# One fused transformer block pair: gathered rows are added at a batch's end and normed in the next; in the last stage one activation moves ahead of a rounding

## The chip, the cores and the metric

The kernel runs on 1 core of one Trainium2 chip. The metric is the device time of one execution in microseconds (us).

## What is computed

Two layers over x of 32 x 100 rows of 512, each a cross attention and a feed-forward part, all with residual adds and tanh gates:

```python
x = x + tanh(g_xattn[0]) * L0_xattn(layernorm(x), ctx)   # a scan over the context, averaged, as a summary row
x = x + tanh(g_ffn[0])   * L0_ffn(layernorm(x))          # mixture of 16 experts, top 2 of each row, and a shared one
x = x + tanh(g_xattn[1]) * L1_xattn(layernorm(x), ctx)   # attention over 361 context rows and the 100 new ones
x = x + tanh(g_ffn[1])   * L1_ffn(layernorm(x))          # block-wise fp8 (e4m3, blocks of 32) gate, up and down
```

The change touches two of these. In L1_xattn the context rows are keys and values as they are, without a projection; q, new keys and new values are projections of the normed rows. Before that attention the output of L0_ffn has to be put together: each row adds its two experts' rows, each with its weight. In L1_ffn the rows, the weights and the hidden rows go through quantize and dequantize:

```python
gate = q(x) @ q(gate_w).T;  up = q(x) @ q(up_w).T
h = silu(gate) * up
out = q(h) @ q(down_w).T      # q: per 32 elements, scale = max|.|/448, round to fp8, times scale
```

## The kernel before

One program of five stages, one after the other: `summary_phase`, `route_phase`, `expert_phase`, `attention_phase`, `mx_phase`. All matmuls of float32 data are three bf16 matmuls of a high and a low half (`PAIRS`): ScalarE writes the high half (`..._hi`), VectorE or GpSimd subtracts it and writes the low half (`..._lo`). Each engine has an instruction stream of its own, written out by hand, with semaphores between them; each stream runs strictly in its order. SyncE (SP) issues the DMAs, but for the gathers, which GpSimd (POOL) issues.

**Attention** (lines 1358 to 1882). 32 batches of 100 rows in groups of NB = 4; `part(t, ...)` of each engine handles group t, batch b = 4t + i, with buffers k = i % 2. TensorE, in batch b: `attend(b-1)` (L1817), `score(b)` (L1831), `output(b-1)` (L1844), `turn_prob(b)` (L1855), `turn_rows(b+4)` (L1773), `new_values(b+1)` (L1799), and after the fourth batch `project(t+1)` (L1787), the queries and new keys of the next group's 400 rows. In front of this runs the preparation of rows: batch n = b + AHEAD with AHEAD = 5. Its steps are

- SP: `load_xin` loads two expert places and two weights of each row (`apick`, L1448) and the row itself (`xin`, L1449);
- POOL: `fetch` waits for these and for the adds of the batch before (there is one buffer `fetched`), then issues two indirect DMAs (L1553), one for each expert;
- DVE: `gathered` adds the two fetched rows to `xin` (L1657), which sets `x2_done`; `moments` takes mean and variance (L1663, L1665);
- POOL: `norm` turns the variance into 1/sqrt (L458, L460);
- DVE: `norm` writes the normed rows `axn` (L1672), which sets `xn_done`; TensorE transposes them in `turn_rows`;
- SP: `send_x2` stores the added rows to HBM (L1455), `sent` waits until they are there.

On SP, batch b is: `turn_keys(b+1)` (three DMA transposes of the context's high and low halves into `KT`, L1477, each after its piece of `values`, the first also after `score(b)`), `load_xin(b+6)`, `load_ctx(b+3)` (L1466, L1468: 512 KB and 210 KB), the store of the finished rows `x3` of batch b-1 (L1512), `send_x2(b+5)`, and the load of `xres` (L1519) once x3 is out. On POOL it is `values(b+1)` (three subtractions, L1542), `norm(b+5)`, `fetch(b+6)`. On DVE, with the softmax steps between, see the diff. `attend(b)` waits for the low half of the turned probabilities (`pT_lo`, L1744 and L1746), `project` for `rows_lo` (L1677), and its third piece on for `project_lo` (L1685), which frees its two banks in turn.

**Last stage** (lines 1885 to 2151). 25 tiles of 128 rows; the hidden width of 2048 goes in two halves j and each half in two pieces v. TensorE, in tile t: `gate_up(t, 0, 0)`, `gate_up(t, 0, 1)` (L2124, 24 matmuls each, gate then up), `down(t-1, 0)` (L2136, 24), `gate_up(t, 1, 0)`, `gate_up(t, 1, 1)`, `down(t-1, 1)`. A piece's banks come free with DVE's `gated` of the piece two before it (`h_done`). ScalarE: `silu` (L2039) of each piece, `hidden_hi` (L2035), `rows_hi` (L2029). DVE: `gated` (L2076, silu times up), `add` (L2093, the residual), `rows(t+1)` (norm and rounding of the next tile's rows; it waits for POOL's root at L2065), and `quantized` (seven instructions by lines 93 to 111 and L2086). POOL: `hidden` is two multiplications and subtractions of a half's 1024 columns (L2005, then, when ScalarE's `hidden_hi` is done, L2008), and `rows` the root (L458, L460) and L1995. SP transposes the halves (L1936, L1946, L1949) and moves rows (L1927, L1954).

Of the kernel before, what the change touches and what calls it, by code (L numbers as in the profile page):

```python
# [14 lines left out]
B, S, D = 32, 100, 512  # L15
# [35 lines left out]
def apart(eng):  # L51


    eng.nop(nofuse=True)
# [22 lines left out]
def later(t, n):  # L77

    return not isinstance(t, int) or t >= n
# [383 lines left out]
def last_of(t, count):  # L463
    return isinstance(t, int) and t == count - 1
# [893 lines left out]
def attention_phase(nc, g, ctx, xs_d, pick_d, eout_d, x2_d, x3_d):  # L1358
# [6 lines left out]
    NB = 4  # L1365
# [6 lines left out]
    AHEAD = NB + 1  # L1372
    with ExitStack() as es:
# [44 lines left out]
        def normed(t, i, more=0):  # L1418

            ahead, place = divmod(i + AHEAD + more, NB)  # L1420
            return not (isinstance(t, int) and t + ahead >= GR)
# [4 lines left out]
        def inside(b, n):  # L1426
            return not isinstance(b, int) or b < n
# [14 lines left out]
        with nc.Block() as block:  # L1442
            @block.sync
            def _(sp):
                def load_xin(n, k):
                    row, picks = rows_of(n, k)
                    signal = rows_in(n, k)[0]
                    sp.dma_start(picks[:, :], pick_d[bass.ds(n * S, S), :]).then_inc(signal, 16)  # L1448
                    sp.dma_start(row, xs_d[bass.ds(n * S, S), :]).then_inc(signal, 16)  # L1449

                def send_x2(n, k):
                    sp.wait_ge(xn_done, n + 1)
                    apart(sp)
                    signal = x2_out[k] if beyond(n, NB) or n < 2 else lead_out[n - 2]
                    sp.dma_start(x2_d[bass.ds(n * S, S), :], rows_of(n, k)[0]).then_inc(signal, 16)  # L1455

                def sent(n, k):
                    if beyond(n, NB):
                        sp.wait_ge(x2_out[k], dma_count(n - 2, k))
                        apart(sp)  # L1460
                    else:
                        sp.wait_ge(x2_out[k] if n < 2 else lead_out[n - 2], 16)

                def load_ctx(b, k):
                    row = ctx[bass.ds(b, 1), :, :].rearrange("a t d -> (a t) d")
                    sp.dma_start(crow[k][:, 0:2, :], row[0:256, :].rearrange("(c p) d -> p c d", p=P)  # L1466
                                 ).then_inc(crow_in[k], 16)
                    sp.dma_start(crow[k][0:LAST, 2, :], row[256:CTX, :]).then_inc(crow_in[k], 16)  # L1468

                def turn_keys(b, k):  # L1470
                    if beyond(b, 1):
                        sp.wait_ge(s_ps, b)
                        apart(sp)
                    for r, (t0, rows) in enumerate(KR):
                        sp.wait_ge(v_lo, b * 3 + r + 1)
                        apart(sp)
                        sp.dma_start_transpose(  # L1477
                            KT[:, :, :, t0:t0 + rows].rearrange("p h c s -> p (h c) s"),
                            V[k][0:rows, r, :, :].rearrange("p h d -> p (h d)")).then_inc(kT_in, 16)

                for n in range(NB):
                    load_xin(n, n % 2)
                load_ctx(0, 0)
                for n in range(2):
                    send_x2(n, n)
                for n in range(2):
                    sent(n, n)
                    load_xin(n + NB, n)
                turn_keys(0, 0)
                load_ctx(2, 0)  # L1490
                for n in range(2, NB):
                    send_x2(n, n % 2)
                for n in range(2, NB):
                    sent(n, n % 2)
                load_ctx(1, 1)
                sp.dma_start(xres[:, :], x2_d[0:S, :]).then_inc(xres_in, 16)
                send_x2(NB, 0)

                def part(t, _):
                    for i in range(NB):  # L1500
                        b, k = t * NB + i, i % 2
                        if not (last_of(t, GR) and i == NB - 1):
                            turn_keys(b + 1, 1 - k)
                        if inside(b + AHEAD + 1, B):
                            sent(b + AHEAD - 1, k)
                            load_xin(b + AHEAD + 1, k)
                        if inside(b + 3, B):
                            load_ctx(b + 3, 1 - k)
                        if beyond(b, 1):
                            sp.wait_ge(x3_done, b)  # L1510
                            apart(sp)
                            sp.dma_start(x3_d[bass.ds(b * S - S, S), :], xres[:, :]).then_inc(x3_out, 16)  # L1512
                        if normed(t, i):
                            send_x2(b + AHEAD, 1 - k)
                        if beyond(b, 1):
                            sp.wait_ge(x3_out, b * 16)
                            apart(sp)
                            sent(b, k)
                            sp.dma_start(xres[:, :], x2_d[bass.ds(b * S, S), :]).then_inc(xres_in, 16)  # L1519
                repeat(sp, Steps(sp, None), GR, part, tail=2)  # L1520
                sp.wait_ge(x3_done, B)
                sp.dma_start(x3_d[B * S - S:B * S, :], xres[:, :]).then_inc(x3_out, 16)
                sp.wait_ge(x3_out, B * 16)
# [120 lines left out]
            def _(dve):  # L1644
# [17 lines left out]
                def moments(n, k):  # L1662
                    st.did(dve.bn_stats(stats[:, k, :], rows_of(n, k)[0]))  # L1663
                    st.settle(alone=True)
                    dve.bn_aggr(mv[:, k, :], stats[:, k, :]).then_inc(stat_done, 1)  # L1665
# [61 lines left out]
                def part(t, u):  # L1727
                    for i in range(NB):
                        b, k = t * NB + i, i % 2
                        if beyond(b, 1):  # L1730
                            attended_lo(b - 1)
                        dve.wait_ge(s_ps, b + 1)
                        if beyond(b, 2):
                            dve.wait_ge(exp_done, b - 1)
                        st.did(dve.tensor_reduce(nmax[:, k:k + 1], bank[0][0:S, 0:KEYS], axis=AX.X, op=ALU.max,
                                                 negate=True))
                        st.settle()
                        dve.tensor_scalar(nmax[:, k:k + 1], nmax[:, k:k + 1], SCALE, None, ALU.mult
                                          ).then_inc(nmax_done, 1)
                        if normed(t, i):  # L1740
                            gathered(b + AHEAD, 1 - k)
                        inverse(b, k)
                        dve.wait_ge(pT_hi, b + 1)
                        dve.tensor_tensor(pT[:, LO, 0:2, :].rearrange("p c s -> p (c s)"), bank[7][:, 0:2 * S],  # L1744
                                          pT[:, HI, 0:2, :].rearrange("p c s -> p (c s)"), ALU.subtract)
                        dve.tensor_tensor(pT[0:LAST, LO, 2:4, :].rearrange("p c s -> p (c s)"),  # L1746
                                          bank[7][0:LAST, 2 * S:4 * S],
                                          pT[0:LAST, HI, 2:4, :].rearrange("p c s -> p (c s)"),
                                          ALU.subtract).then_inc(pT_lo, 1)
                        if not last_of(t, GR):  # L1750
                            rows_lo(b + NB, 1 - u, i)
                        if beyond(b, 1):
                            add(b - 1, 1 - k)
                        if normed(t, i):
                            moments(b + AHEAD, 1 - k)
                        if not (last_of(t, GR) and i == NB - 1):
                            new_values_lo(b + 1, 1 - k)
                        if normed(t, i):
                            norm(b + AHEAD, 1 - k)
                        if i == NB - 1 and not last_of(t, GR):  # L1760
                            project_lo(t + 1)
                repeat(dve, st, GR, part, unroll=2, tail=2)
# [122 lines left out]
def mx_phase(nc, g, x3_d, out_f):  # L1885
# [5 lines left out]
    with ExitStack() as es:  # L1891
# [31 lines left out]
        with nc.Block() as block:  # L1923
# [100 lines left out]
            def _(act):  # L2024
# [15 lines left out]
                rows_hi(0, 0)  # L2040

                def part(t, k):
                    if later(t, 1):
                        hidden_hi(t - 1, 1)
                    silu(t, 0, 0)
                    silu(t, 0, 1)
                    if not last_of(t, NT):
                        rows_hi(t + 1, 1 - k)
                    silu(t, 1, 0)
                    hidden_hi(t, 0)  # L2050
                    silu(t, 1, 1)
# [127 lines left out]
```

## Time and profile before

| | before |
|---|---|
| median of 3 runs | 2279.23 us (2273.35 to 2280.06) |
| the profiled execution | 2282.14 us, span 2280.4 us |
| busy, share of the span: PE | 87% |
| DVE / POOL / ACT | 64% / 35% / 25% |
| attention stage in the span | about 928 to 1447 us |
| last stage in the span | 1451 us to the end |

The profiler records one execution. PE is TensorE, PEld its weight loads, DVE VectorE, ACT ScalarE, POOL GpSimd, SP SyncE. A row of the timeline has the start in us, the duration in us, the engine, the line, the operation, output<-inputs, and in brackets how long the engine had been idle before it and what it waited for; the duration of rows that are merged (x12) is from the first start to the last end, and ends of matmuls are modelled, so that start to start is the better measure for them. "issue" stands where nothing that the profile shows was waited for.

### The profile page before, as it was taken

What the parts mean: (1) busy time and instruction counts of PE and PEld (TensorE: products, weight loads), DVE (VectorE), ACT (ScalarE), POOL (GpSimd) and SP (SyncE); (2) the same over time, 40 slices, a digit from 0 to 9 for tenths busy, and PEclk for the clock granted to TensorE, in tenths of its full rate; (3) what the DMA queues carried; (4) which work ended last, traced back from release to release, by engine and by line L of the source; (5) the groups of instructions that cost most, each with busy time, mean ns of one, the idle gap of its engine ahead of it and who ended that gap; (6) DMA issues with size and microseconds to landing.
All of it is one profiled execution on the core that took longest, in us unless ns stands there. A gap on an engine that the chain in (4) does not pass through costs nothing. (4 is left out here: it accounts for less than half of the span.)

```text
span 2280.4 us, 35910 instructions
## 1 busy us (share of the span) xinstructions
PE 1992.1 (87%) x12303; PEld 1120.2 (49%) x12303; DVE 1457.7 (64%) x2430; ACT 572.3 (25%) x1085; POOL 802.0 (35%) x632
## 2 busy tenths in 40 slices
PE   6862898899789993999988899599999999999998
PEld 1221445645467772666656666344444444444443
DVE  8967667774268884444545443377676777767774
ACT  1112122312156662323223233111111111111111
POOL 4545433343022234333334342033333333333332
PEclk9995899999999996999999999899999999999999
DMA  8737231312177774656567665223232232223322
GB/s 275 245 119 243 92 139 66 109 64 71 46 246 254 257 248 123 162 151 163 149 179 166 153 156 128 63 47 74 64 68 65 61 74 64 64 62 67 73 56 56
DMA packets 363336, 282.85 MB, mean 124 GB/s; under 512 B 249766, under 2 KB 274342, under 8 KB 363248
## 3 DMA queue, kind: packets, MB, share of 16 engines
q1 hardware_dynamic: 353104, 260.12, 41.9%
q0 software_dynamic: 10144, 21.53, 3.1%
q8 instruction: 59, 0.97, 0.2%
q14 instruction: 29, 0.24, 0.0%
HBM read 166.68 MB, written 62.70 MB: 101 GB/s over the span
## 5 line engine op out<-in xcount | busy, mean ns | idle before, releaser
L2124 PE MATMUL bank<-gateT,xqT 128*128 128x512 bf16 x1200 | 277.4, 381 | 37.1 <-DMA xqT<-mxb 20.4
L2124 PE MATMUL bank<-upT,xqT 128*128 128x512 bf16 x1200 | 275.4, 379 | 0.0
L2136 PE MATMUL bank<-downT,mhT 128*128 128x512 bf16 x1200 | 269.3, 382 | 6.6 <-DMA mhT<-hb 6.6
L2124 PEld LDWEIGHTS bank<-gateT,xqT 128*128 128x128 bf16 x1200 | 115.5, 98 | 186.7 <-DVE hraw L2076 26.0
L2005 POOL TENSOR_TENSOR hq<-hr,hscale 128x1024 f32<-128x1024 f32 x50 | 95.6, 1911 | 288.3 <-DVE hr L2086 288.3
L2136 PEld LDWEIGHTS bank<-downT,mhT 128*128 128x128 bf16 x1200 | 117.6, 98 | 150.4 <-DMA mhT<-hb 7.1
L2124 PEld LDWEIGHTS bank<-upT,xqT 128*128 128x128 bf16 x1200 | 117.2, 98 | 141.8
L2076 DVE TENSOR_TENSOR hraw<-mact,bank 128x512 f32<-128x512 f32 x100 | 68.4, 684 | 179.5 <-ACT mact L2039 179.5
L2035 ACT ACTIVATE hb<-hq 128x1024 bf16<-128x1024 f32 x50 | 52.8, 1057 | 439.5 <-POOL hq L2005 439.5
L1542 POOL TENSOR_TENSOR V<-arow,V 128x512 bf16<-128x512 f32 (+1 forms) x96 | 110.0, 1175 | 144.0 <-ACT V L1600 143.4
L1787 PE MATMUL bank<-xgT,wT 128*128 128x400 bf16 x768 | 140.6, 348 | 18.5 <-DVE xgT L1677 12.7
L1330 PE MATMUL bank<-xsT,gu 128*128 128x256 bf16 (+1 forms) x1152 | 131.0, 276 | 0.9 <-DVE xsT L1254 0.8
L2008 POOL TENSOR_TENSOR hb<-hq,hb 128x1024 bf16<-128x1024 f32 x50 | 106.7, 2133 | 61.0 <-ACT hb L2035 61.0
L1330 PEld LDWEIGHTS bank<-xsT,gu 128*128 128x128 bf16 (+1 forms) x1152 | 117.1, 107 | 17.4 <-issue 6.3
L942 PE MATMUL bank<-xT,gs 128*128 128x384 bf16 (+3 forms) x720 | 114.4, 311 | 9.8 <-DVE hs L770 8.8
L1787 PEld LDWEIGHTS bank<-xgT,wT 128*128 128x128 bf16 x768 | 77.4, 101 | 81.8 <-issue 29.0
L1657 DVE SCALAR_TENSOR_TENSOR xin<-fetched,apick,xin 100x512 f32<-100x512 f32 x58 | 50.2, 865 | 103.3 <-DMA fetched<-eout_d,apick 102.0
L942 PE MATMUL bank<-xT,us 128*128 128x384 bf16 (+3 forms) x720 | 111.4, 306 | 0.0
L958 PE MATMUL bank<-ds_,hsT 128*128 128x512 bf16 (+1 forms) x450 | 106.8, 390 | 0.0
L1817 PE MATMUL bank<-pT,V 128*128 128x100 bf16 (+1 forms) x1152 | 78.2, 220 | 28.1 <-DVE pT L1746 16.3
L396 PE MATMUL bank<-crow,wcol 128*4 128x512 f32 (+1 forms) x192 | 92.5, 634 | 11.5 <-DVE wcol L332 11.5
L942 PEld LDWEIGHTS bank<-xT,gs 128*128 128x128 bf16 (+1 forms) x720 | 71.3, 102 | 48.0 <-issue 15.0
(255 smaller groups left out, 3507.2 us busy)
## 6 DMA issues: line engine op xcount, KB each, us to landing
crow<-in_ctx SPq DMA_DIRECT2D x32, 512.0 KB, 4.7
arow<-in_ctx SPq DMA_DIRECT2D x32, 512.0 KB, 4.1
gu_raw<-in_L_ffn_w_gate SPq DMA_DIRECT2D x16, 704.0 KB
gu_raw<-in_L_ffn_w_up SPq DMA_DIRECT2D x16, 704.0 KB, 6.2
slots_d<-zeros SPq DMA_DIRECT2D x4, 2048.0 KB
xs<-slots_d SPq DMA_DIRECT2D x16, 512.0 KB, 4.2
down_raw<-in_L_ffn_w_down SPq DMA_DIRECT2D x16, 512.0 KB, 4.5
eout_d<-eo SPq DMA_DIRECT2D x32, 256.0 KB, 2.1
```

The costliest lines, as they stand in the source:

```text
L396: ins = pe.matmul(bank[0][0:4, :], wcol[0:rows, r, m, :], crow[m][0:rows, r, :], start=m == 0 and r == 0, stop=m == 3 and r == 2)
L942: ins = pe.matmul(bank[2 * (q % 2) + v][0:rows_, 0:tn * P].rearrange("r (t q) -> r t q", q=P), w_[:, w, c, i0:i0 + rows_], xT[:, t0:t0 + t ...
L958: ins = pe.matmul(bank[4 + j % 3][:, :], hT[0:rows_, a, c, j * P:(j + 1) * P], ds_[0:rows_, w, c, :], start=n == 0, stop=n == 17)
L1330: ins = pe.matmul(bank[(k + m) % 2][0:rows, u * CAP:(u + 1) * CAP], gu[k][:, w, u, c, i0:i0 + rows], xsT[k][:, a, c, :], start=n == 0, sto ...
L1542: pool.tensor_tensor(V[k][0:rows, r, LO, :], crow[k][0:rows, r, :], V[k][0:rows, r, HI, :], ALU.subtract).then_inc(v_lo, 1)
L1787: ins = pe.matmul(bank[4 + q % 2][:, 0:NB * S], wT[:, h, c, w, (q % DC) * P:(q % DC + 1) * P], xgT[u][:, a, c, :], start=n == 0, stop=n == 11)
L1817: ins = pe.matmul(bank[1][:, c * S:(c + 1) * S], keys, pT[0:rows, a, r, :], start=n == 0, stop=n == 11)
L2005: pool.tensor_tensor(blocks(hq[j][:, :]), blocks(hr[:, :]), wide(hscale[:, :], MXB), ALU.mult).then_inc(hdq_done, 1)
L2008: pool.tensor_tensor(hb[j][:, LO, :], hq[j][:, :], hb[j][:, HI, :], ALU.subtract).then_inc(hq_lo, 1)
L2076: dve.tensor_tensor(hraw[:, v * D:(v + 1) * D], act_g[v][:, :], bank[2 + v][:, :], ALU.mult).then_inc(h_done, 1)
L2124: ins = pe.matmul(bank[2 * u + v][:, :], xqT[k][:, a, c, :], w[:, h, c, i0:i0 + D], start=n == 0, stop=n == 11)
L2136: ins = pe.matmul(bank[6 + k][:, :].rearrange("p (r q) -> p r q", r=4), hT[j][:, a, c, :], downT[:, h, 2 * j + c // 4:16:4, c % 4, :], sta ...
```

## The change

In the attention stage, on DVE, `gathered` and `moments` of batch b+5 go to the end of batch b, behind `new_values_lo`, and `norm` of that batch goes into batch b+1, where `gathered` had been (so batch b now norms b+4). On SP, `send_x2` waits for the adds (`x2_done`) instead of the norm and moves to the head of the following batch; `load_xin` moves behind `load_ctx` and the store of x3 and waits for the norm (`xn_done`) too. In the last stage, on ScalarE, `silu(t, 0, 0)` goes ahead of `hidden_hi(t-1, 1)`. What each instruction computes stays the same.

```diff
                 def send_x2(n, k):
-                    sp.wait_ge(xn_done, n + 1)
+                    sp.wait_ge(x2_done, n + 1)
                     apart(sp)
...
                 for n in range(2):
                     sent(n, n)
+                    sp.wait_ge(xn_done, n + 1)
                     load_xin(n + NB, n)
...
                 for n in range(2, NB):
                     sent(n, n % 2)
+                sp.wait_ge(xn_done, NB)
                 load_ctx(1, 1)
...
                         b, k = t * NB + i, i % 2
+                        if beyond(b, 1) and inside(b + AHEAD - 1, B):
+                            send_x2(b + AHEAD - 1, k)
                         if not (last_of(t, GR) and i == NB - 1):
                             turn_keys(b + 1, 1 - k)
-                        if inside(b + AHEAD + 1, B):
-                            sent(b + AHEAD - 1, k)
-                            load_xin(b + AHEAD + 1, k)
                         if inside(b + 3, B):
                             load_ctx(b + 3, 1 - k)
                         if beyond(b, 1):
                             sp.wait_ge(x3_done, b)
                             apart(sp)
                             sp.dma_start(x3_d[bass.ds(b * S - S, S), :], xres[:, :]).then_inc(x3_out, 16)
-                        if normed(t, i):
-                            send_x2(b + AHEAD, 1 - k)
+                        if inside(b + AHEAD + 1, B):
+                            sent(b + AHEAD - 1, k)
+                            sp.wait_ge(xn_done, b + AHEAD)
+                            apart(sp)
+                            load_xin(b + AHEAD + 1, k)
...
-                        if normed(t, i):
-                            gathered(b + AHEAD, 1 - k)
+                        if inside(b + AHEAD - 1, B) and beyond(b, 1):
+                            norm(b + AHEAD - 1, k)
                         inverse(b, k)
...
                             add(b - 1, 1 - k)
-                        if normed(t, i):
-                            moments(b + AHEAD, 1 - k)
                         if not (last_of(t, GR) and i == NB - 1):
                             new_values_lo(b + 1, 1 - k)
                         if normed(t, i):
-                            norm(b + AHEAD, 1 - k)
+                            gathered(b + AHEAD, 1 - k)
+                            moments(b + AHEAD, 1 - k)
                         if i == NB - 1 and not last_of(t, GR):
                             project_lo(t + 1)
...
                 def part(t, k):
+                    silu(t, 0, 0)
                     if later(t, 1):
                         hidden_hi(t - 1, 1)
-                    silu(t, 0, 0)
                     silu(t, 0, 1)
```

## Rows read from the trace of the kernel before

**Rows 1.** Waits over the attention stage (who waited for whom: us, times, longest).

```profile
DVE xin L1657 <- DMA fetched<-eout_d,apick: 86.1, 21, 6.8
```

**Rows 2.** Busy time by stretch: groups two and seven of the attention stage.

```profile
1061.46:1129.22 67.76, 61.74 (x514) 42.92 (x512) 32.92 (x68) 21.41 (x48) 25.75 (x28) 0.95 0.62 162
...
1337.01:1399.98 62.97, 59.91 (x513) 42.29 (x512) 30.16 (x63) 21.41 (x48) 20.88 (x22) 0.97 0.62 151
```

**Rows 3.** Timeline of the group that starts at 1061.46.

```profile
1061.46 0.57 PE L1817 MATMUL bank<-pT,V 128*128 128x100 bf16 x9
...
1067.21 2.51 DVE L1657 SCALAR_TENSOR_TENSOR xin<-fetched,apick,xin 100x512 f32<-100x512 f32 x2
...
1071.39 0.29 SPq L1449 DMA_DIRECT2D xin<-xs_d  x1
...
1071.90 0.57 PE L1817 MATMUL bank<-pT,V 128*128 128x100 bf16 x9
...
1072.73 0.69 DVE L1690 TENSOR_TENSOR Vn<-bank,Vn 100x512 bf16<-100x512 f32 x1
...
1075.46 1.17 POOL L1553 DMA_INDIRECT fetched<-eout_d,apick  x1 [1.68 <-issue]
...
1081.56 1.54 DVE L1657 SCALAR_TENSOR_TENSOR xin<-fetched,apick,xin 100x512 f32<-100x512 f32 x2 [4.09 <-DMA fetched<-eout_d,apick]
...
1082.10 1.24 SPq L1477 DMA_TRANSPOSE KT<-V  x1
...
1084.20 0.29 SPq L1449 DMA_DIRECT2D xin<-xs_d  x1
...
1084.45 0.65 PE L1817 MATMUL bank<-pT,V 128*128 128x100 bf16 x9 [1.95 <-DVE pT L1746]
...
1088.14 2.04 PE L1831 MATMUL bank<-KT,qT 128*100 128x361 bf16 x12
...
1088.33 1.18 POOL L1553 DMA_INDIRECT fetched<-eout_d,apick  x1 [1.16 <-DMA xin<-xs_d]
...
1111.29 18.09 PE L1787 MATMUL bank<-xgT,wT 128*128 128x400 bf16 x96 [3.00 <-DVE xgT L1677]
```

**Rows 4.** Timeline, where `score` waited for the turned keys.

```profile
1231.52 5.78 SPq L1477 DMA_TRANSPOSE KT<-V  x3
...
1239.09 2.04 PE L1831 MATMUL bank<-KT,qT 128*100 128x361 bf16 x12 [0.52 <-DMA KT<-V]
```

**Rows 5.** Chain that ended last: the last stage's first load (start, us, what).

```profile
1450.97 2.71 DMA mxin<-x_d
```

**Rows 6.** View of line 1466 (`load_ctx`), its landing times.

```profile
DMA to landing us min/median/max: 3.9/4.1/5.8
```

**Rows 7.** DMA issues from 1061 to 1132 us: times, KB, median us to landing.

```profile
arow<-in_ctx SPq DMA_DIRECT2D x4, 512.0 KB, 4.2
```

**Rows 8.** Busy time by stretch: one tile of the last stage.

```profile
1920.78:1952.60 31.82, 31.21 (x146) 13.95 (x144) 23.15 (x34) 4.68 (x7) 11.12 (x9) 1.00 0.30 66
```

**Rows 9.** Timeline of that tile's beginning and of its wait.

```profile
1912.04 2.75 PE L2124 MATMUL bank<-gateT,xqT 128*128 128x512 bf16 x12
...
1917.22 5.34 PE L2136 MATMUL bank<-downT,mhT 128*128 128x512 bf16 x24
...
1918.52 1.06 ACT L2039 ACTIVATE mact<-bank 128x512 f32<-128x512 f32 x2
1918.69 2.14 POOL L2008 TENSOR_TENSOR hb<-hq,hb 128x1024 bf16<-128x1024 f32 x1 [1.25 <-ACT hb L2035]
1919.13 0.69 DVE L2076 TENSOR_TENSOR hraw<-mact,bank 128x512 f32<-128x512 f32 x1 [3.68 <-ACT mact L2039]
...
1921.92 0.22 POOL L458 TENSOR_SCALAR mrstd<-mmv 128x1 f32<-128x1 f32 x1 [1.09 <-DVE mmv L2063]
...
1922.83 0.55 DVE L2065 TENSOR_SCALAR mxn<-mxin,mmv,mrstd 128x512 f32<-128x512 f32 x1 [1.07 <-POOL mrstd L460]
...
1928.35 2.77 PE L2124 MATMUL bank<-gateT,xqT 128*128 128x512 bf16 x12 [0.61 <-DVE hraw L2076]
```

## The prediction, made before the changed kernel had run

> **What bounds the kernel now.** I read the busy shares by slice first, then the waits, then the timeline, once for a group of four batches of the attention stage and once for a row tile of the last stage. The change touches nothing else.
>
> In the attention stage (928 to 1447 us) TensorE is the busiest engine, but a group of four batches takes 67.76 us where its matmuls, run back to back, need about 57.9 [rows 2]: 10.44 us for a batch without a wait (the first to the second `attend` [rows 3]) times four, and some 16.2 for `project`. The waits name the first culprit: VectorE stood 86.1 us before the adds of `gathered`, because the gathered rows had not landed [rows 1]. The adds stand ahead of `inverse` and the pT subtraction, so TensorE waits too: 1.95 us before the third `attend` and 3.00 before `project` [rows 3]. After the 1.95 us the clock falls to its lower level: that `attend` takes 3.69 us, start to start with the next `score`, for about 2.15 (1.5 more).
>
> Why are the rows late? The timeline shows a loop through three queues [rows 3]. SyncE issues the last key transpose (1082.10), then picks, rows (1084.20, 2.1 later), then context. GpSimd starts the gather at 1088.33, 4.13 after the rows' issue (4.07 one batch earlier); behind the gather on its in-order queue stand the three subtractions of `values`, and SyncE's next key transposes wait for these. From gather start to last transpose: 1075.46 to 1082.10, 6.64. So 6.64 + 2.1 + 4.1 = 12.85 us a turn; 1075.46 to 1088.33 is 12.87. The second to fourth batches run at the pace of this loop, and it doesn't pass through VectorE.
>
> In the last stage (1451 us to the end) TensorE's clock is full and its busy share near 98%, yet a tile takes 31.82 us [rows 8] where 24 matmuls start over 5.18 us [rows 9], so that 144 need 31.10. The missing 0.7 is one wait a tile: the second half's `gate_up(t, 1, 1)` waits for `gated(t, 0, 1)`, which stands behind `rows(t+1)` on VectorE (0.61 idle by the row, a little more start to start) [rows 9].
>
> **Part one, the last stage.** `silu(t, 0, 0)` could start when its matmuls end, near 1912.1, where those of the next piece begin, but stands behind `hidden_hi`, which waits for GpSimd, and starts at 1918.52 [rows 9]. After the change VectorE's `gated(t, 0, 0)` follows its `quantized` at once: its idle of 3.68 us goes. Not all arrives. `rows(t+1)` needs a reciprocal root from GpSimd, which is in the second half of `hidden` until 1918.69 + 2.14 = 1920.83; today it starts the root at 1921.92 after 1.09 idle, and it can start no sooner than 1920.9. So the chain to `gated(t, 0, 1)` shortens by 1.0 us, not 3.7. The present loop closes without TensorE (`gated(t,0,1)`, quantize, GpSimd, ScalarE, GpSimd again, root, `rows`): 31.82 becomes 30.8, below TensorE's 31.10. What is late next is TensorE itself: the gain is 0.72 a tile. Tile 0 has no `hidden_hi` ahead, tile 1's root already starts right behind GpSimd's subtraction, and the last has no `rows` after it: 22 tiles, **-16 us**. `hidden_hi` costs nothing: at 1912.1 ScalarE is idle and done again 5 us before `hidden_hi` is ready. SyncE's `send` comes 3 us sooner and is out of `turn_hidden`'s way.
>
> **Part two, attention.** VectorE gets one 0.55 us `norm` in the place of two adds, so pT is never late; adds and moments (1.54 + 0.04 + 0.9 us) go behind `new_values_lo`. The price lies in the queues. Call the first `attend` of a group 0 (today 1061.46).
>
> SyncE now issues after the last key transpose: context (1.64 later), its rest, x3, then picks and rows, each 0.5 to 0.6 apart: rows at +3.84 instead of +2.1. Their landing is the unknown, no row of before has them behind 722 KB of context. Bounds: 2.71 us for a load with nothing ahead [rows 5], 5.8 for the slowest context load [rows 6]. I take 4.1: it is the measured 4.07 and 4.13, and the queue gives the same. Context's 512 KB land 4.2 after issue [rows 7], its 210 KB I put at as much after theirs, so today 922 KB are in some 5.4 us after the rows' issue; another 200 KB at the overall rate is 0.9 more, so that 1,122 KB (x3 and the rows last) would be in 6.3 after the first context issue: 1.64 + 6.3 = 7.9 = 3.84 + 4.1. The loop is 6.64 + 7.94 = 14.6 us, longer than 12.85.
>
> Turn by turn. The first gather cannot start before the moments moved to the batch's end and the root: `new_values_lo` starts at 11.3 [rows 3] and ends at 11.95, adds and moments 14.45, root 15.5 (about 1 us, as from GpSimd's start to `mxn` in [rows 9]), gather **16.0** (today 14.0). Last transpose 22.6. The keys land 3.1 later (last piece of the three issued near 1236.0, `score` released 1239.09 [rows 4]): third `score` at **25.7**, with TensorE idle from 23.1, and 1.4 of lower clock after it. Next gather 22.6 + 7.94 = 30.6, last transpose 37.2, fourth `score` **40.3**. Its batch takes 8.3 more plus 1.4 for the clock: `project` at **50.0** (today 49.83). Only two turns stand ahead of it where three did, which pays for the longer turns. In that batch the adds stand ahead of `project_lo`: 50.0 + 0.8 + 0.65 for new values, adds and moments until 54.0, first subtraction 54.6, third piece of `project` 0.5 late: next group at **66.9**, against 67.76. The gather of the fourth batch's rows (45.2 + 6.2 = 51.4) is just in time. Six such groups: 6 x -0.9 = -5. The seventh has no rows to gather in its last batch and takes 62.97 today [rows 2]; its `score` waits for keys stay: 50.0 + 16.3 = 66.3, +3.4. The eighth has no gathers. **Attention: -2 us**, from -12 (landing 2.7) to +31 (5.8: 1.5 more on the first gather, 1.7 on each later, 71.8 a group, 69.5 for the seventh). `attended_lo` now starts behind the moments at 14.4, ends near 15.0, when `output` wants it: 0 to 0.1.
>
> SyncE's new wait for `xn_done` costs nothing, since `norm` runs at 5.7; queued behind it are only rows and xres. x3 goes out before it, and the xres load leaves near +16, a batch before it is used. `send_x2` at a batch's head finds its adds done.
>
> The same group shows a contention: the two adds took 2.51 us while GpSimd ran `values`, and 1.54 alone [rows 3]. In the fourth batch `values` would end at 51.2 and the adds start at 51.4, too close to exclude an overlap of 1 us. The Trainium skill, "SBUF — State Buffer", section "Who interferes with whom", has it as a rule against this change: a VectorE instruction with two SBUF inputs contends with a GpSimd one that reads SBUF, and the one that comes second is blocked. The trace agrees in the 2.51.
>
> **Sum.** -16 - 2 = -18 us on the profiled 2282.14 (span 2280.4), 2.9 above the median of 2279.23: **2261 us** as a median.
>
> **The rivals.** (A, 0.10) *Slower: rows stuck behind context.* If they land 5.4 us or more after issue, two to three turns grow by 1.3 each and attention loses over 24 us: at 5.8, +31 - 16, 2294. For it: 512 and 210 KB and x3 now stand ahead; against it: the rate above, and that context itself takes 4.1 in the median [rows 6]. The skill's "DMA: Bandwidth & Descriptors", section "Queues, rings and completion order", has descriptors consumed in ring order on each DMA engine; this would hold the rows back until context is through, and no row of before shows that order here. (B, 0.09) The same at 4.7 to 5.4: +10 to +24, total near 2278, no change. (C, 0.08) *The last stage doesn't gain*: TensorE then waits for something a little behind `gated`, as the other waits on `h_done` would have it; -2 alone, 2277. Against it: the loop closes without TensorE. (D, 0.07) *Attention is set free*: were the keys never late, groups would take 59 to 60: 7 x -8 - 16, about 2210 to 2225. For it: 86 us of VectorE idle. Against it: the loop of rows 3. (E, 0.08) *Adds blocked by `values`*: +1 us of `project` in six groups, 2267.
>
> **How the numbers follow.** The forecast has 0.58: 2251 (landing 2.7) to 2270 (landing 4.6). The range of 2243 to 2284 leaves out D (0.07), the worse half of A (0.05) and some 0.08 for what I have not thought of. 0.3% is about what a measurement of this kernel can tell from no change, 6.8 us. Faster: forecast, D, E, 0.73; within: B and C, 0.17; slower: A, 0.10.
>
> **What would show it.** Last stage: TensorE's wait for `hraw` gone from tile 2 on, tiles of 31.1, VectorE idle before `mxn` instead of before `hraw`. Attention: VectorE's wait for `fetched` nearly gone; TensorE's waits for pT and xgT gone, and in their place 2 to 3 us before `score`, for KT, in the third and fourth batch; gathers 14.6 apart; GpSimd waiting for the rows. Wrong if the KT waits are absent (D), if rows land over 5 us after issue (A, B), or if tiles stay at 31.8 (C).

## The result: slower, although one half of the change did what it was forecast to do

| | before | changed |
|---|---|---|
| median, all runs | 2280.06 us (9 runs) | 2290.21 us (9 runs) |
| ratio, 95% interval | | 1.0046 (1.0031 to 1.0061) |
| profiled execution: span | 2280.4 us | 2287.4 us |
| attention, first matmul of `project` to first of the last stage | 558.4 us | 584.3 us |
| last stage, its first matmul to the end of the span | 813.5 us | 796.0 us |

The forecast was 2261, with 2243 to 2284 as its range. The last stage gave 17.5 us (16 had been forecast); attention lost 25.9 (a gain of 2 had been forecast).

**The last stage after.** A tile's beginning in the timeline, as in [rows 9], of a tile that starts at another time:

```profile
1947.40 5.34 PE L2139 MATMUL bank<-downT,mhT 128*128 128x512 bf16 x24
...
1958.59 0.69 DVE L2079 TENSOR_TENSOR hraw<-mact,bank 128x512 f32<-128x512 f32 x1 [2.16 <-ACT mact L2042]
...
1959.58 2.13 POOL L2011 TENSOR_TENSOR hb<-hq,hb 128x1024 bf16<-128x1024 f32 x1 [1.17 <-ACT hb L2038]
...
1961.68 0.22 POOL L458 TENSOR_SCALAR mrstd<-mmv 128x1 f32<-128x1 f32 x1
```

`gated(t, 0, 0)` now starts at 1958.59, ahead of GpSimd's subtraction (1959.58) and not behind it, and the root starts at 1961.68 without idle time, directly behind that subtraction (1959.58 + 2.13 = 1961.71), where it had 1.09 us [rows 9]. TensorE still waits for `hraw` in the first two tiles (2.07 and 1.50 us); from the third on it has no such wait, and its tiles are 31.1 us apart. The stretch view shows a later one (in [rows 8] 31.82 us, 31.21 of them busy):

```profile
1929.20:1960.20 31.00, 30.90 (x144) 14.04 (x144) 23.03 (x33) 4.92 (x7) 11.39 (x9) 1.00 0.31 68
```

**Attention after.** The same waits view as [rows 1], then the stretch view of the groups two and seven, as [rows 2]:

```profile
POOL fetched L1557 <- DMA xin<-xs_d: 120.8, 22, 7.6
...
PE bank L1834 <- DMA KT<-V: 50.2, 14, 4.4
...
DVE xin L1661 <- DMA fetched<-eout_d,apick: 12.8, 9, 5.4
```

```profile
1001.80:1073.00 71.20, 63.24 (x513) 43.99 (x512) 32.35 (x68) 21.44 (x48) 26.29 (x28) 0.90 0.60 154
...
1357.63:1424.99 67.36, 60.05 (x513) 42.03 (x512) 30.34 (x64) 21.43 (x48) 20.65 (x22) 0.97 0.63 143
```

VectorE's 86.1 us before the adds [rows 1] are down to 12.8, just as the change means it to be, and TensorE no longer waits for VectorE's half of pT. It waits for the keys instead, 14 times, twice in each of seven groups, 50.2 us in all; and GpSimd waits 120.8 us for the rows, which are the head of the chain. A group takes 71.2 us, at a lower mean clock than in [rows 2] (0.90 for 0.95). The chain, in the timeline of the group that begins at 1001.80:

```profile
1019.40 1.17 POOL L1557 DMA_INDIRECT fetched<-eout_d,apick  x1 [2.14 <-DMA xin<-xs_d]
...
1026.04 1.24 SPq L1477 DMA_TRANSPOSE KT<-V  x1
...
1027.49 0.43 SPq L1466 DMA_DIRECT2D arow<-in_ctx  x1
...
1028.71 0.31 SPq L1513 DMA_DIRECT2D x_d<-xres  x1
1029.06 3.86 PE L1834 MATMUL bank<-KT,qT 128*100 128x361 bf16 x12 [4.08 <-DMA KT<-V]
...
1029.91 0.29 SPq L1449 DMA_DIRECT2D xin<-xs_d  x1
...
1034.84 1.42 POOL L1557 DMA_INDIRECT fetched<-eout_d,apick  x1 [5.85 <-DMA xin<-xs_d]
...
1038.91 4.65 SPq L1477 DMA_TRANSPOSE KT<-V  x3
...
1045.50 3.86 PE L1834 MATMUL bank<-KT,qT 128*100 128x361 bf16 x12 [3.61 <-DMA KT<-V]
```

From gather to last transpose 1019.40 to 1026.04, 6.64 us, the same as before; from there to the rows' issue 3.87 (3.84 forecast); and from issue to gather 4.93. The turn is 15.4 us. In the last row GpSimd had been idle for 5.85 us. TensorE's `score` waits 4.08 us for the keys and then runs at the lower clock (granted 0.51 from 1029.06 to 1033.69): 3.86 us for its first twelve matmuls, 2.04 in [rows 4]. The next turn repeats this: three transposes, the last near 1042.3, and a `score` that waits 3.61 us.

### The profile page after: what moved, and what is told of

The parts are those of the page before. It is cut to its first block and busy times, and to the rows that moved or that the text cites. A ratio compares the mean times of both kernels' runs of the same rounds, so it can differ in the third digit from the quotient of the medians.

```text
span 2287.4 us, 35853 instructions
## 1 busy us (share of the span) xinstructions
PE 1991.1 (87%) x12227; PEld 1128.6 (49%) x12303; DVE 1457.6 (64%) x2430; ACT 578.5 (25%) x1085; POOL 800.7 (35%) x632
## 5 line engine op out<-in xcount | busy, mean ns | idle before, releaser
L2127 PE MATMUL bank<-gateT,xqT 128*128 128x512 bf16 x1150 | 266.4, 381 | 26.9 <-DMA xqT<-mxb 20.8
L1790 PE MATMUL bank<-xgT,wT 128*128 128x400 bf16 x768 | 135.9, 338 | 8.9 <-DVE qT L1689 7.6
L2042 ACT ACTIVATE mact<-bank 128x512 f32<-128x512 f32 x100 | 59.4, 594 | 322.3 <-PE bank L2127 322.3
L1834 PE MATMUL bank<-KT,qT 128*100 128x361 bf16 x384 | 86.9, 392 | 50.2 <-DMA KT<-V 50.2
L1557 POOL DMA_INDIRECT fetched<-eout_d,apick x58 | 65.8, 1135 | 144.5 <-DMA xin<-xs_d 120.8
```

The source lines that it names most:

```text
L1790: ins = pe.matmul(bank[4 + q % 2][:, 0:NB * S], wT[:, h, c, w, (q % DC) * P:(q % DC + 1) * P], xgT[u][:, a, c, :], start=n == 0, stop=n == 11)
L1834: ins = pe.matmul(bank[0][0:S, at:at + n_], qT[:, a, c, i * S:(i + 1) * S], rhs, start=n == 0, stop=n == 11)
L2127: ins = pe.matmul(bank[2 * u + v][:, :], xqT[k][:, a, c, :], w[:, h, c, i0:i0 + D], start=n == 0, stop=n == 11)
```

## The experiments

All ratios are against the kernel before. In the tables and texts "attention" and "last stage" are the two stretches of the table above, from one profiled execution each.

### Each part alone

The last stage's part is the three-line move of `silu(t, 0, 0)`, with everything else as before; the attention part is the rest of the diff.

> The kernel before with the last stage's part of the change alone: silu(t, 0, 0) ahead of hidden_hi(t-1, 1). My theory: the two parts are independent; this one gives tiles of 31.1 us for 31.8 and -16 us, about 2264. Rival: the changed kernel's shorter last stage is an effect of how attention hands over, and this part alone gives 0 to -5.

Measured: 2257.97 us, ratio 0.9903 (0.9882 to 0.9924). The profile has 797.7 us of last stage for 813.5, and 553.1 of attention for 558.4.

> The kernel before with the attention part of the change alone. My theory: this part costs what the changed kernel's attention stage costs in its trace (it hands over 24 us later, groups of 71 us for 65 to 70), so +24 to +27 us, about 2306. Rival (one of the two profiled executions was unlucky): +5 to +12.

Measured: 2307.47 us, ratio 1.0129 (1.0101 to 1.0158); attention 580.9, last stage 812.7. So the parts are of opposite sign, and within the noise independent: -22 and +28 make +6, and +10 was measured. The 5 us of e1 beyond the last stage are in an attention stage whose code is the same; its groups vary by themselves (from the second to the seventh, 62.97 to 70.66 us before).

### Is it the place of the rows' load, or the moved adds?

e3 takes the changed kernel and puts the rows ahead; e4 takes the kernel before and puts them behind:

```diff
 # e3, against the changed kernel
                             turn_keys(b + 1, 1 - k)
+                        if inside(b + AHEAD + 1, B):
+                            sent(b + AHEAD - 1, k)
+                            sp.wait_ge(xn_done, b + AHEAD)
+                            apart(sp)
+                            load_xin(b + AHEAD + 1, k)
                         if inside(b + 3, B):
                             load_ctx(b + 3, 1 - k)
 ...
-                        (the same five lines, behind the x3 store)
 # e4, against the kernel before: the lines with sent and load_xin from
 # ahead of load_ctx to behind the x3 store
```

> The changed kernel with load_xin put back directly behind turn_keys, ahead of the context load and the x3 store; adds, norm and send_x2 stay where the change put them. Queue theory: rows are issued 2.1 us after the last key transpose instead of 3.8, land in 4.1 instead of 5 to 5.7, a turn of the loop is 12.9 us for 15.6, groups near 65 us, -35 to -42 us against the changed kernel: 2248 to 2255. Rival (the adds and moments at a batch's end delay root, gather and keys by themselves): within 5 us of the changed kernel, 2285 to 2295, keys still 3 to 4 us late.

> The kernel before with one edit on SyncE: load_xin behind the context load and the x3 store; adds, norm and send_x2 as before, and the last stage as before. Queue theory: the loop (key transpose, rows, gather, values, key transpose) takes 15.6 us for 12.85 and three of its turns stand in a group, so +8 a group, seven groups, +45 to +58 us: 2325 to 2338. Rival (the moved adds are the cause): no more than +5 us.

Measured: e3 2274.06 us, ratio 0.9977 (0.9959 to 0.9995), attention 567.7. e4 2338.3 us, ratio 1.0260 (1.0238 to 1.0281), attention 615.2.

e4 shows that the place of the rows' load is enough: one reordering on SyncE, with all of VectorE's code as before, costs 58 us. Its waits view shows GpSimd's wait for the rows, and VectorE's for the gather behind it:

```profile
DVE xin L1657 <- DMA fetched<-eout_d,apick: 115.2, 21, 7.8
POOL fetched L1553 <- DMA xin<-xs_d: 100.3, 22, 6.1
```

e3 gets back 16 of the 32 us that separate the changed kernel from e1, and not the 35 to 42 that I expected. So the loop is not the whole story. Its timeline shows what took over, first on VectorE's new norm:

```profile
1028.86 1.18 POOL L1557 DMA_INDIRECT fetched<-eout_d,apick  x1 [2.78 <-DMA xin<-xs_d]
1030.34 1.07 POOL L1557 DMA_INDIRECT fetched<-eout_d,apick  x1 [0.30 <-issue]
1030.82 4.29 DVE L1676 TENSOR_SCALAR axn<-xin,amv,arstd 100x512 f32<-100x512 f32 x1
1031.45 3.37 POOL L1546 TENSOR_TENSOR V<-arow,V 128x512 bf16<-128x512 f32 x3
1035.17 0.56 PE L1776 MATMUL bank<-ident,axn 100*128 100x100 f32 x4 [2.17 <-DVE axn L1676]
```

An instruction of 0.55 us takes 4.29: it ends at 1035.1, 0.3 us after the third subtraction on GpSimd (1034.8). Everything behind it on VectorE is late by as much, the low half of pT among it. This happens in each of the first seven groups of e3, with 3.4 to 4.4 us. In the changed kernel the longest norm took 1.44; there the late rows keep GpSimd idle at this time. Second, the add of a batch waited for its `xres`, whose load stands on SyncE behind the x3 round trip, here for 3.20 us, with `project_lo` behind it:

```profile
1186.45 0.75 DVE L1712 SCALAR_TENSOR_TENSOR xres<-bank,grinv,xres 100x512 f32<-100x512 f32 x1 [3.20 <-DMA xres<-x_d]
```

### Context or x3: what makes the rows land late?

Two orders between those of the changed kernel and of e3: x3 store, rows, context (e7), and context, rows, x3 store (e8).

> The changed kernel with the order x3 store, load_xin, load_ctx on SyncE: the context is behind the rows, the x3 store ahead. Landing of the rows (issue of xin to start of the gather, where it waits for it): 4.1 to 4.4 us if context's 722 KB made the 5.1 of the changed kernel, 4.8 or more if the x3 store did. Time by the loop: 2275 to 2285.

> The changed kernel with the order load_ctx, load_xin, x3 store on SyncE: the context is ahead of the rows, the x3 store behind. Landing of the rows: 5 or more if context makes it, 4.1 to 4.4 if the x3 store did. Time by the loop: 2283 to 2290.

Measured, in one execution each: e7 2270.62 us, attention 562.8; e8 2281.29 us, attention 576.8. Both landings are as I expected, both times 2 to 4 us below my ranges. In e7 nothing but the place of the context load differs from the changed kernel, and attention is 21.5 us shorter. The landing of the rows, from issue of `xin` to the start of the gather, over the gathers from 990 us on that waited for it:

| order on SyncE | ahead of the rows | landing, median us (gathers) |
|---|---|---|
| before | nothing | 4.00 (6) |
| e3 | nothing | 3.94 (10) |
| e7 | x3, 200 KB | 4.29 (14) |
| e8 | context, 722 KB | 5.05 (17) |
| e4 | context and x3 | 4.97 (18) |
| changed | context and x3 | 5.23 (19; 4.70 to 6.04) |

The context costs a microsecond of landing, the x3 store a third; the rest of e8's price is the issue, 1.2 us later behind two instructions.

### The long norm

```diff
 # e6, against e3
                             attended_lo(b - 1)
+                        if inside(b + AHEAD - 1, B) and beyond(b, 1):
+                            norm(b + AHEAD - 1, k)
                         dve.wait_ge(s_ps, b + 1)
 ...
-                        (the norm behind nmax)
```

> The kernel with rows ahead of context (e3_rows_ahead), and norm(b+4) on VectorE moved from behind nmax to ahead of the wait for score. In e3 the norm, 0.55 us of work, takes 4.1 to 4.4 us in one batch of nearly every group, over GpSimd's second gather issue and all three subtractions of values, and pT is late by it. Port theory (VectorE's norm and GpSimd's instructions lock each other out of SBUF): at the new place GpSimd is idle in that batch, no norm takes over 1.5 us, TensorE's 13 us of waits for axn go: -10 to -25 us against e3, 2250 to 2264. Rival (the long norm is a wait for its inputs that the trace counts as work): it stays as long wherever it stands, no gain.

Measured: 2272.21 us, ratio 0.9973 (0.9955 to 0.9991). The longest norm is 2.49 us and those of 4 are gone, so they were not a wait for inputs; but the time is that of e3 within 2 us, where I had expected 10 to 25 less. TensorE's wait for the norm went, and its wait for the keys grew from 25.5 to 34.7 us, the adds' wait for `xres` from 9.3 to 16.9. An obstacle taken away behind which another one stood.

### The second buffer for xres

```diff
-        xres = sb("xres", [S, D])
+        xres = [sb(f"xres{k}", [S, D]) for k in range(2)]
-        xn = [sb(f"axn{k}", [S, D]) for k in range(2)]
+        xn = [sb("axn", [S, D])] * 2                        # memory for it
-                            sp.wait_ge(x3_out, b * 16)
+                            if beyond(b, 2):
+                                sp.wait_ge(x3_out[k], dma_count(b - 2, k))
```

with semaphores by buffer, and `norm(n)` waiting for the transposes of n-1 (`x_ps`, n).

> e3_rows_ahead with the second xres buffer. In e3 VectorE's add waited up to 3.2 us for the xres load in most groups, and project_lo stood behind it. If that is what kept e3 at 2274 where the loop gives 2250, 2255 to 2265. If the long norms (4.2 us) are, it stays within 5 us of 2274.

> e6_norm_early with the second xres buffer: both causes that held e3 back are gone at once. In e6 no norm took over 2.5 us, yet the adds waited 17 us for xres and the keys were 35 us late in all. If the two add up, 2250 to 2260; if the loop of rows, gather and values is all that counts by now, within 5 us of 2272.

> e1_last_only (attention as before, last stage changed) with the second xres buffer: the control for the two others. Before, the loop of rows, gather and values is the bound, and the xres load ends a batch ahead of its use: no change against 2258, within 4 us.

| kernel | median us | ratio (95%) | attention |
|---|---|---|---|
| e3 rows ahead | 2274.06 | 0.9977 (0.9959 to 0.9995) | 567.7 |
| e10, with xres2 | 2259.89 | 0.9915 (0.9884 to 0.9947) | 557.0 |
| e6 norm early | 2272.21 | 0.9973 (0.9955 to 0.9991) | 566.4 |
| e12, with xres2 | 2251.74 | 0.9888 (0.9856 to 0.9921) | 540.0 |
| e1 last stage alone | 2257.97 | 0.9903 (0.9882 to 0.9924) | 553.1 |
| e11, with xres2 | 2269.21 | 0.9962 (0.9944 to 0.9980) | 561.9 |

Both causes were real: together they give 22 us (e3 to e12), the buffer alone 14, the norm's place 8 once the buffer is there and before that 2, which is within the noise. e12 is the change's own idea, adds last, with its side effects mended, and it is 38 us faster than the changed kernel. e11 missed: the buffer was to be free in the old order and costs 11 us; VectorE's wait for the gathered rows is 94.7 us in it and 86.0 in e1. The trace has the gather land later: 5.6 us after its issue in the median, 4.5 in e1. In e11 the xres load, no longer held back by the wait for x3, is issued within about 1 us of the gather, in e1 1.5 to 3.8 us behind it. That the two compete fits these numbers; no run tests it.

### Cutting the loop

The turn through SyncE and GpSimd is the bound of both kernels, so I cut it, with VectorE's order as before and the last stage changed:

```diff
                     for i in range(NB):                     # SyncE
                         b, k = t * NB + i, i % 2
+                        if inside(b + AHEAD + 1, B):
+                            sent(b + AHEAD - 1, k)
+                            sp.wait_ge(xn_done, b + AHEAD)
+                            apart(sp)
+                            load_xin(b + AHEAD + 1, k)
                         (turn_keys)
+                        if normed(t, i):
+                            send_x2(b + AHEAD, 1 - k)       # waits for x2_done
                         (load_ctx, x3 store, xres)
 ...
                         values(b + 1, 1 - k)                # GpSimd
+                        if normed(t, i, 1):
+                            fetch(b + AHEAD + 1, k)
                         if normed(t, i):
                             norm(b + AHEAD, 1 - k)
-                            (fetch)
```

> A version made to beat both. Last stage as in the change. VectorE's order as before. The loop through the three queues is cut: SyncE's send_x2 waits for the adds alone and goes directly behind turn_keys, load_xin goes to the head of a batch, ahead of turn_keys (it waits for the stored rows and for the norm of the batch before), and GpSimd issues fetch(b+6) ahead of the root of b+5, directly behind values. Queue theory: rows land and the gather is issued before values of the next batch is due, so neither the adds nor the keys are late; groups of 59 to 62 us for 63 to 70, attention 40 to 60 us shorter, 2200 to 2220 us. Rival (the gathers or keys are bound by DMA traffic itself, not by the order): groups stay above 65 and it ends near the kernel with the last stage's part alone, 2250 to 2260.

Measured: 2309.91 us, ratio 1.0144 (1.0116 to 1.0173), attention 600.2. A clear miss, and the same lesson once more. The rows are early, but SyncE's wait for the x3 store, which stands ahead of the next key transposes in every version, is now the long one: 197.2 us in all where the kernel before has 77.0 (`SPq L54 <- DMA x_d<-xres`, 938 to 1505 us). It holds back transposes whose values are ready:

```profile
1101.01 0.31 SPq L1518 DMA_DIRECT2D x_d<-xres  x1
...
1102.18 3.55 POOL L1546 TENSOR_TENSOR V<-arow,V 128x512 bf16<-128x512 f32 x3
...
1109.16 0.29 SPq L1523 DMA_DIRECT2D xres<-x_d  x1
1110.99 5.16 SPq L1477 DMA_TRANSPOSE KT<-V  x3
...
1120.07 1.14 PE L1835 MATMUL bank<-KT,qT 128*100 128x361 bf16 x3 [6.55 <-DMA KT<-V]
```

The values of the first transpose were ready near 1103.4; it was issued at 1110.99, since x3, issued at 1101.01, was out only shortly before the load of `xres` at 1109.16. TensorE waits 6.55 us. With the second xres buffer that wait is gone:

> e5_loop_cut with a second buffer for xres, so that SyncE no longer waits for the x3 store to be out (its memory is that of the second axn buffer, which the order of e5 doesn't use). In e5 the next key transposes stood behind that wait: x3 was issued at 1101.01, xres at 1109.16, the transposes at 1110.99 though their values were ready. Queue theory, mended: SyncE's batch has no wait for a round trip but the one for the stored rows, the keys come in time, groups of 59 to 64 us, 2200 to 2240 us. Rival: the wait just moves to the stored rows (sent at a batch's head), keys still 2 us late in most batches, 2250 to 2290.

Measured: 2246.31 us, ratio 0.9861 (0.9836 to 0.9886), attention 535.0: 6 us above the 2240 that I had as the upper end. The waits for the keys are nearly gone, and the gather is the bound again, by its own latency (6.9 us to landing in the median, 4.6 before) behind the adds that free its one buffer:

```profile
POOL fetched L1560 <- DVE xin L1664: 72.1, 20, 7.5
DVE xin L1664 <- DMA fetched<-eout_d,apick: 60.1, 21, 6.4
...
PE bank L1838 <- DMA KT<-V: 1.9, 3, 0.8
```

It is the fastest of all, 44 us below the changed kernel and 32 below the one before, measured beside it.

## Why the prediction was wrong, point by point

- *Last stage, -16 us, chain shortened by 1.0 and not by 3.7, TensorE next*: right. 17.5 us in the changed profile, 15.4 to 17.7 in the ten others with this part; the root starts directly behind GpSimd's subtraction; TensorE's tiles are 31.1. VectorE, which is behind in the first tiles, catches up: its moments come 30.7 us apart seven times, close to the 30.8 of the loop without TensorE, and then 31.1.
- *6.64 us from gather to last transpose, rows issued 3.84 after it, keys landing 3.1 after it, waits in the third and fourth batch*: right in the first turn (6.64, 3.87, 3.0) and in the 14 waits. In the second turn of the group shown it is 7.5 from gather (1034.84) to last transpose (near 1042.3).
- *Landing of the rows 4.1*: **this is the step that failed.** It measured 5.23 behind context. The argument that 1,122 KB at the overall rate are in at the same time treated the queue as one stream with one rate, and was calibrated with a landing (4.2) that I had put at the same value for the second piece without a row. It was also summed wrong: 922 KB in 5.4 us makes 1.2 us for another 200 KB and not 0.9, so that even this argument gives 4.4. The range of the group time was given for 2.7 to 5.8, so the true value lay inside; but the likeliest case stood at the wrong end.
- *1.4 us of lower clock behind each wait for keys*: too little. `score` took 4.79 us for 2.56 behind the waits of 4.08, 2.2 more. The waits were also longer than the 2.6 us that I had forecast. Per group, measured from its first `attend`:

| | forecast | measured (group at 1001.80) |
|---|---|---|
| first gather | 16.0 | 17.6 |
| third `score` | 25.7 | 27.3 |
| second gather | 30.6 | 33.0 |
| fourth `score` | 40.3 | 43.7 |
| `project` | 50.0 | 54.5 |
| next group | 66.9 | 71.2 |

 The group is 4.3 us over the forecast. Of these, 2.4 are the landing (5.67 for 4.1 in the first turn, 4.93 in the second), 1.0 is the longer way from the second gather to the keys, and 1.1 the lower clock up to `project`; 0.2 come back behind it. The first gather waited for its rows, not for the moments and the root as forecast.
- *The sum of attention, -2 us*: group by group the stage lost 3.1 us in the first (57.3 before, 60.4 now), 14.7 in the second to sixth together, 4.4 in the seventh, and gained 0.5 in the eighth. That is 21.7 of the 25.9. The other 4.2 were lost ahead of the first group, where the forecast had nothing: `project`'s third piece waited 4.00 us for `project_lo` (0.51 before), which stands behind the adds of the first gathered rows, and the 12.35 us behind the wait had a granted clock of 0.86, where they had 1.00 before. From the gather to these adds it is 9.2 us (903.20 to 912.37), 6.2 before (905.04 to 911.23). In the ten profiled kernels that have the new waits for `xn_done` ahead of the loop, the stretch from `project`'s first matmul to the first group takes 32.0 to 35.0 us, in the four without them 30.0 to 31.9. What in it does this, no run separates. So of the 28 us between -2 and 25.9, some 17 are the landing (2.4 in each of seven groups, an estimate from the one group shown), 4.2 this stretch, and the rest the clock and the longer turns.
- *Rival A* (slower, rows stuck behind context, 0.10) is what happened to the time, at the landing of rival B (4.7 to 5.4, "no change", 0.09), because the clock, the second turn and the stretch ahead of the loop added their part; e4, e7 and e8 show the mechanism of both. The Trainium skill, "DMA: Bandwidth & Descriptors", section "Queues, rings and completion order", describes descriptors consumed in ring order on each DMA engine. The order table agrees in sign: 4.0 with nothing ahead, 5.0 to 5.2 behind context. Whether the whole of context is waited out stays open: its large piece lands 4.0 after an issue 2.4 us earlier than that of the rows, its small one 4.3 after an issue 1.8 earlier, so all of it is in 2.5 us after the rows' issue, and they land 2.7 us after that. This is the 2.71 of a load with nothing ahead [rows 5] and less than the 4.0 of the rows themselves.
- *Rival D* (attention set free) fell as argued; *rival C* too. *Rival E*, adds blocked by `values`, did not decide anything; but the same contention came in another place, the norm, where I had booked 0.55 us and no price for a collision. In the changed kernel it was hidden (1.44 at most); in e3 it is 4.2.
- *SyncE's new waits cost nothing*: nothing shows a cost of `xn_done` inside the loop; ahead of it the 4.2 us above are open. Of the xres load I said that it leaves a batch ahead of its use, and e3 shows it 3.2 us late as soon as the loop is shorter.

## What to carry to other kernels

A wait that the profile puts at the top (86 us of VectorE) can be removed without any gain when the loop that makes the transfer late doesn't pass through the waiting engine: follow the late transfer back through the in-order queues until the chain closes, and ask of every edit whether it shortens that loop. Moving a small load behind a big one in the same queue costs twice, by its later issue and by its later landing, and here it cost 58 us with nothing else changed. And when a queue is in order, every wait for a round trip in it (here a store's completion before a reload) is a wait of all that stands behind: a second buffer removed it for 14 us (e3 to e10) and 64 (e5 to e9), and cost 11 in the old order (e11).

## What the runs showed of the hardware that I had not expected

An instruction of VectorE can be held for as long as GpSimd has instructions in a row: the norm of 0.55 us took 4.29 from 1030.82 on, over one gather issue and three subtractions without a slot between them, although it had begun ahead of the subtractions (1031.45). The Trainium skill, "SBUF — State Buffer", section "Who interferes with whom", describes an exclusive lock held for one instruction, with the loser blocked, and takes a VectorE instruction with a single SBUF input outside the 2-port modes as free of it. The norm has one large SBUF input and takes 0.55 us alone for its 512 columns; the trace doesn't show its port mode, but it shows that it was blocked, and through several instructions of the other engine. It does not always have to wait for the last of them: in e5, where it starts 0.05 us after the first of three subtractions, it takes 2.49 us and ends after the second, and the three take 3.55 us for 3.38.

```profile
1102.18 3.55 POOL L1546 TENSOR_TENSOR V<-arow,V 128x512 bf16<-128x512 f32 x3
1102.23 2.49 DVE L1676 TENSOR_SCALAR axn<-xin,amv,arstd 100x512 f32<-100x512 f32 x1 [3.69 <-POOL arstd L460]
```

The time that a store of 200 KB takes depends on what the same queue was given just ahead of it, as with the rows. From the issue of x3 to the load of `xres` that waits for it, the median is 4.8 us in the changed kernel, where context is issued ahead of x3 (1028.71 to 1033.44 in the group shown), 3.1 in e7, where x3 goes first, and 7.3 in e5, where the x2 store and context go ahead. The change from the first to the second is the order of issue alone; in e5 more differs.
